# Down products of the last two chunks tile by tile, and the next rows' transposes ahead of the first finished tile

### What does this kernel compute?

```python
xn = layernorm(x)                                   # x: 2 x 1024 x 512, float32
Wr[i, j] = w[0, i] * dv0 ** (j - i)                 # for j >= i, else 0
Wc[i, j] = w[1, j] * dv1 ** (j - i)
attn = einsum('bes,st->bet', xn, Wr + Wc) + bias
probs = softmax(xn @ gate_w); top_w, top_idx = top_k(probs, 2); top_w /= sum(top_w)
# tokens sorted by expert (8 experts, D = 512, M = 1792)
h = silu(ragged_dot(rows, w1)) * ragged_dot(rows, w3)
ffn = sum over k of top_w * unsort(ragged_dot(h, w2))
out = x + attn + ffn
```

### What was edited?

Of chunk 5's down products, all but the last two tiles go first (with more than two tiles); then come the five transposes in a row, each with the waits it had; then tile by tile what is left of chunk 5 and the whole of chunk 6, so that one tile after another is finished. Chunk 5's buffers are reported as used ahead of the last tile's chunk 6. The other chunks keep their order.

```diff
--- before.py
+++ after.py
@@ -1227,39 +1227,33 @@
                 pe.reg_add(bank_free, bank_free, 1)
                 pe.reg_add(all_g, all_g, 1)
 
-            def down(c, n_tiles, tokens, n_units, blocks):
-
-
-                v_hi, v_lo = w2_hi[W2_BUF[c]], w2_lo[W2_BUF[c]]
-                h_hi, h_lo = gT_hi[c % 2], gT_lo[c % 2]
+            def gT_of(n_units):
+
                 pe.reg_add(chunk_gT, chunk_gT, n_units)
                 pe.wait_ge(gT_ready, chunk_gT)
-                for j in reversed(range(n_tiles)):
-                    if j == TPS - 1 and tail_of(tokens):
-                        if MP - 1 in blocks:
-
-                            for q in range(2 * MP):
-                                k, h = divmod(q, 2)
-                                at_d = k * D + h * D // 2
-                                last = pe.matmul(out_ps[j][q * SHORT:(q + 1) * SHORT, 0:D // 2], g_tail[c % 2][:, k, :],
-                                                 raw2[c][:, at_d:at_d + D // 2], start=(c == 0), stop=(c == NCH - 1),
-                                                 tile_position=(0, q * SHORT))
-                            if c == NCH - 1:
-                                last.then_inc(out_full, 1)
-                        continue
+
+            def down_tile(c, j, tokens):
+                if j == TPS - 1 and tail_of(tokens):
+
+                    for q in range(2 * MP):
+                        k, h = divmod(q, 2)
+                        at_d = k * D + h * D // 2
+                        last = pe.matmul(out_ps[j][q * SHORT:(q + 1) * SHORT, 0:D // 2], g_tail[c % 2][:, k, :],
+                                         raw2[c][:, at_d:at_d + D // 2], start=(c == 0), stop=(c == NCH - 1),
+                                         tile_position=(0, q * SHORT))
+                else:
+                    v_hi, v_lo = w2_hi[W2_BUF[c]], w2_lo[W2_BUF[c]]
+                    h_hi, h_lo = gT_hi[c % 2], gT_lo[c % 2]
                     rows = min(P, tokens - j * P)
-                    for k in blocks:
+                    for k in range(MP):
                         part = slice(k * D, (k + 1) * D)
                         for i, (lhs, rhs) in enumerate(((h_hi, v_hi), (h_hi, v_lo), (h_lo, v_hi))):
                             last = pe.matmul(out_ps[j][0:rows, :], lhs[:, k, j * P:j * P + rows], rhs[:, part],
                                              start=(c == 0 and k == 0 and i == 0),
                                              stop=(c == NCH - 1 and k == MP - 1 and i == 2))
-                    if c == NCH - 1 and k == MP - 1:
-                        last.then_inc(out_full, 1)
-                if c < NCH - 1:
-                    last.then_inc(chunk_used, 2 if c == 0 else 1)
-                elif k == MP - 1:
-                    pe.reg_add(tiles, tiles, n_tiles)
+                if c == NCH - 1:
+                    last.then_inc(out_full, 1)
+                return last
 
             def superblock(s, n_tiles, tokens, mark):
                 n_units = len(units_of(0, tokens))
@@ -1272,20 +1266,18 @@
                         pe.wait_ge(xT_ready, s * TPS + TPS)
                     for unit in units_of(step, tokens):
                         up(step, *unit)
-                    if step > 0:
+                    if 0 < step < NCH - 1:
 
                         pe.wait_ge(lo2_done, s * NCH + (step + RAW_CREDIT))
                         if step == 1:
 
                             pe.wait_ge(y_ready, tiles)
-                        down(step - 1, n_tiles, tokens, n_units, range(MP))
-
-
-
-                pe.wait_ge(lo2_done, s * NCH + (NCH + RAW_CREDIT))
-                for n in range(TPS):
-                    if n == 2:
-                        down(NCH - 1, n_tiles, tokens, n_units - 1, range(MP - 1))
+                        gT_of(n_units)
+                        for j in reversed(range(n_tiles)):
+                            last = down_tile(step - 1, j, tokens)
+                        last.then_inc(chunk_used, 2 if step == 1 else 1)
+
+                def next_rows(n):
                     pe.wait_ge(gathered[TPS - 1 - n], s * 16 + 32)
 
                     if n == 0:
@@ -1297,7 +1289,26 @@
                     else:
                         pe.wait_ge(xT_ready, s * TPS + (TPS + n - 2))
                     turn(turn_bank(tokens, n), xg[TPS - 1 - n], xT_full, 1)
-                down(NCH - 1, n_tiles, tokens, 1, range(MP - 1, MP))
+
+
+
+                order = list(reversed(range(n_tiles)))
+                early = order[:-2] if n_tiles > 2 else order
+                pe.wait_ge(lo2_done, s * NCH + (NCH - 1 + RAW_CREDIT))
+                gT_of(n_units)
+                for j in early:
+                    last = down_tile(NCH - 2, j, tokens)
+                for n in range(TPS):
+                    next_rows(n)
+                pe.wait_ge(lo2_done, s * NCH + (NCH + RAW_CREDIT))
+                gT_of(n_units)
+                for j in order:
+                    if j not in early:
+                        last = down_tile(NCH - 2, j, tokens)
+                    if j == 0:
+                        last.then_inc(chunk_used, 1)
+                    down_tile(NCH - 1, j, tokens)
+                pe.reg_add(tiles, tiles, n_tiles)
 
             superblock_loop(pe, "pe", superblock, aligned=False, hinted=True)
 
```

### What did one profiled run look like?

How to read it: one execution, slowest core, us unless ns; L and a number is a source line. 1 busy time by engine, 2 the same in 40 slices (tenths; PEclk the granted TensorE clock), 3 DMA queues, 4 the chain that set the end, 5 groups by cost and what they waited for, 6 DMA issues and landing times.

```text
span 1069.9 us, 17138 instructions
## 1 busy us (share of the span) xinstructions
PE 1023.0 (96%) x5990; PEld 889.1 (83%) x5991; DVE 502.2 (47%) x792; ACT 393.6 (37%) x639; POOL 347.4 (32%) x258
## 2 busy tenths in 40 slices
PE   3489999999999999999999999999999999999995
PEld 2279999888888888989889898899998888888884
DVE  7754535335443536444353444445353353635452
ACT  5414333433343323432334333442334332343323
POOL 4133411445123512334124431135212451234323
PEclk9669999999999999999999999999999999999998
DMA  7766234542274434543165340653405443454424
GB/s 280 251 206 205 68 119 138 102 167 69 71 206 91 126 118 137 106 161 94 46 191 100 113 138 1 196 100 118 128 26 174 101 126 118 138 118 147 138 77 94
DMA packets 101039, 136.44 MB, mean 128 GB/s; under 512 B 9473, under 2 KB 70145, under 8 KB 100929
## 3 DMA queue, kind: packets, MB, share of 16 engines
q1 hardware_dynamic: 88304, 106.27, 30.4%
q0 software_dynamic: 12688, 29.57, 13.8%
HBM read 118.18 MB, written 21.83 MB: 131 GB/s over the span
## 4 chain that ended last, share of the span: by engine, by line
PE 94%; DVE 3%; ACT 1%; issue 1%; DMA 0%; ACTq 0%; DVEq 0%
PE up_ps L1223 60%; PE out_ps L1254 29%; PE up_ps L1126 2%; PE out_ps L1244 1%; PE out_ps L1187 1%; ACT xn L709 1%; DVE dv L852 0%; DMA dv<-_L_attn_decay_value_dram 0%; ACT xnT L689 0%; DVE pick_rest L961 0%; DVE stats L861 0%; PE out_ps L1148 0%; DVE pick_lane L970 0%; PE out_ps L1157 0%; DVE xnT L883 0%
## 5 line engine op out<-in xcount | busy, mean ns | idle before, releaser
L1223 PE MATMUL up_ps<-xT_hi,w_hi 128*128 128x272 f32 (+1 forms) x1344 | 433.2, 322 | 1.4 <-DVE xT_lo L1026 1.4
L1223 PE MATMUL up_ps<-xT_lo,w_hi 128*128 128x272 f32 (+1 forms) x1344 | 433.3, 322 | 0.0
L1223 PE MATMUL up_ps<-xT_hi,w_lo 128*128 128x272 f32 (+1 forms) x1344 | 433.2, 322 | 0.0
L567 POOL TENSOR_TENSOR w_lo<-w_raw,w_hi 128x1024 fp32r<-128x1024 f32 x57 | 151.7, 2662 | 539.0 <-ACT w_hi L754 539.0
L1223 PEld LDWEIGHTS up_ps<-xT_hi,w_hi 128*128 128x128 f32 x1344 | 253.2, 188 | 20.1 <-DVE xT_lo L1026 1.8
L1223 PEld LDWEIGHTS up_ps<-xT_lo,w_hi 128*128 128x128 f32 x1344 | 253.1, 188 | 18.2
L1223 PEld LDWEIGHTS up_ps<-xT_hi,w_lo 128*128 128x128 f32 x1344 | 253.0, 188 | 17.6
L1101 DVE TENSOR_TENSOR g<-up_ps,silu 128x272 f32<-128x272 f32 (+2 forms) x168 | 85.3, 508 | 291.7 <-PE up_ps L1223 291.7
L788 ACT ACTIVATE gT_hi<-g 128x272 fp32r<-128x272 f32 (+2 forms) x168 | 82.2, 489 | 356.7 <-DVE g L1101 356.7
L1254 PE MATMUL out_ps<-w_hi,gT_hi 128*128 128x512 f32 x448 | 178.7, 399 | 0.0
L1254 PE MATMUL out_ps<-w_hi,gT_lo 128*128 128x512 f32 x448 | 174.8, 390 | 0.0
(11 more groups left out here) (154 smaller groups left out, 535.8 us busy)
## 6 DMA issues: line engine op xcount, KB each, us to landing
w_raw<-in_L_ffn_w_dram SPq DMA_DIRECT2D x177, 512.0 KB, 5.6
xs<-in_L_attn_x_dram SPq DMA_DIRECT2D x8, 512.0 KB, 7.0
xn_rows<-xn SPq DMA_DIRECT2D x16, 256.0 KB, 2.2
base_x<-xn_rows SPq DMA_DIRECT2D x16, 256.0 KB
out_dram<-base_sum POOLq DMA_DIRECT2D x16, 256.0 KB, 5.6
slot_w<-token_weights,scatter_ids POOLq DMA_INDIRECT x48, 2.3
x_rows<-xn_rows,gather_ids POOLq DMA_INDIRECT x40, 5.5
out_dram<-x_rows,scatter_ids POOLq DMA_INDIRECT x36, 5.3
```

Source lines behind the costliest of these rows:

```text
L567: pool.tensor_tensor(w2_lo[W2_BUF[c]][:, :], raw2[c][:, :], w2_hi[W2_BUF[c]][:, :].bitcast(F32), ALU.subtract).then_inc(lo2_done, 1)
L1223: last = pe.matmul(bank[:, 0:n], lhs[:, block], rhs[:, k, first:first + n], start=(i == 0), stop=(i == 3 * DC - 1))
```

### How long did it take before?

| | |
|---|---|
| median of three runs | 1071.51 us |
| profiled execution: time, span | 1071.56 us, 1069.9 us |
| PE (TensorE) busy | 1023.0 us (96%) |
| DVE (VectorE), ACT (ScalarE), POOL (GpSimd) busy | 502.2, 393.6, 347.4 us |
| share of PE in the chain that ended last | 94% |
| of it L1223 (up), L1254 (down), L1126 (transposes) | 60%, 29%, 2% |
| scatters (L652) on POOL | x32, 50.1 us |

### What happened to the run time?

The edit cost 0.76% of the run time.

| | before | after |
|---|---|---|
| median | 1070.78 us (4 runs) | 1078.35 us (4 runs) |
| ratio | | 1.0076, 95% interval 1.0060 to 1.0091 |
| profiled span | 1069.9 us | 1077.4 us |

A forecast was written before the change was run, and what follows sets the result against it. The prediction took TensorE to bound the loop and summed 1071.5 + 11.2 (waits at transposes) - 3.6 (shorter end) - 0.6 (fewer switches) = 1078.5 us, between 1074.0 and 1081.5.

The forecast's parts named there:

- TensorE bounds the loop and the change removes no work: At both kinds of superblock boundary TensorE's chain of waits has no gap; the change moves work there and removes none.
- A wait at the fourth transpose, and a short one at the fifth, 11.2 us in all: Eight boundaries: fourth transpose waits for the first's bank, 1.7 us plus 0.15 (512 tokens), about 0.95 with fifth (544).
- The 190.3: In a 544-token superblock, the time the fourth transpose is due, against its bank free at 191.0.
- The wait's cause: ScalarE splits the next weights ahead of the copies: At the boundaries, ScalarE splits the next chunk's weights before its first copy, so the first tile's bank is freed late.
- Fewer switches between transposes and matmuls save 0.6 us: On TensorE, fewer switches between transposes and matmuls may give another 0.6 us, an estimate.
- The end is 3.6 us shorter: Kernel's end: last scatter starts 1.8 us after its matmul instead of 5.4 us after the last matmul, saving 3.6 us.
- 1078.5 us: Whole kernel: predicted time, between 1074.0 and 1081.5 us; slower by over 0.2% given 0.81.
- the start: The time of 1071.5 us to which the forecast added its wait and from which it took its gains.

### Why was the prediction right, and where it was not?

The main cause, shown: TensorE, which bounded the loop without a gap, now waits in each of the eight superblocks for the bank that the fourth transpose writes. The trace lists 8.3 us of idle time there, none before. With the fourth and fifth transposes moved behind 2.77 us of down matmuls or more, and nothing else changed, the wait was gone and the kernel took 1068.42 us instead of 1078.35.

**TensorE bounds the loop and the change removes no work.** Right: between the first two boundaries it took 103.4 us before and after.

**A wait at the fourth transpose, and a short one at the fifth, 11.2 us in all.** The sum was close. Idle time of 1.53 us in a 512-token and 0.54 us in a 544-token superblock, and 0.38 us more in the two transposes behind it (1.25 us instead of 0.87), make 4 x 1.90 + 4 x 0.92 = 11.3 us. Split between the two transposes it was off: the fourth was given 1.7 and 0.7 us and waited less, the fifth 0.15 us, and the two cost 0.38 us more. The forecast sum is also a little larger than its own terms: in the 544-token superblock, the fourth transpose due at 190.3 against a bank free at 191.0, and 0.15 us for the fifth, make 0.85 us and not 0.95, so that the eight come to 10.8 us. The 190.3 also rests on 2.72 us for the 12 down matmuls behind the short tile, which take 2.94 us before and 2.95 us after.

**The wait's cause: ScalarE splits the next weights ahead of the copies.** This step failed for half the superblocks. In the 544-token ones ScalarE began the first copy 0.02 us after the first tile's transposes ended (188.75), so the split, over at 188.68, was just out of the way; the bank's round trip, 0.45 us of transposes, 0.61 us on ScalarE and 0.70 us on VectorE, 1.85 us with the gaps, is simply longer than the 1.31 us of three transposes. With the five transposes in a row behind all of chunk 5's down products, where ScalarE stood ready 1.60 us ahead, TensorE still waited 0.54 us eight times and the kernel took 1078.74 us. With the copies put ahead of the splits in the changed kernel the idle time fell from 8.3 to 4.3 us: the splits add about 1 us in the 512-token superblocks, no more. The prediction's durations held the round trip too, which is why its sum came out.

The Trainium skill, Perfetto Trace Analysis, section Optimizing Tensor Performance, asks that independent matmul groups rotate through PSUM banks so that the copy-out of one overlaps the next group's matmuls. The trace agrees: three banks in rotation suffice here with 2.77 us of other matmuls in between, and do not with none.

**Fewer switches between transposes and matmuls save 0.6 us.** This estimate was too large. A boundary grew by 0.89 us where the waits were 0.92 us, and by 1.85 us where they were 1.90 us; over eight that is about 0.3 us.

**The end is 3.6 us shorter.** The mechanism was right as far as the scatters go, and the term too large. The last scatter did start 3.8 us sooner relative to the last matmul (5.38 us behind it before, 1.60 us now), but the end of the span came only 2.65 us sooner (11.91 us behind the last matmul, now 9.26). The step that failed is that the scatters alone set the end. Before, they did: the last scatter, started at 1063.37, had landed at 1069.47 of 1069.9, and ScalarE's last instruction was over at 1068.08. Now the last scatter has landed at 1075.43, and the span ends at 1077.4. GpSimd, which issues the scatters, also runs through its superblock loop for six empty superblocks: before it had done so at 1068.61, ahead of the landing, now from 1069.52 to 1076.98, and it goes on to the closing barrier at 1077.03 without waiting for the scatters. ScalarE's last instruction, behind its branches out of the loop, starts 7.70 us after the last scaled tile and is over at 1076.88. The instructions of the loop's head (L622) and of the barrier (L119), after; POOLq and ACTq are the instructions that do not count as busy, so the profile's chain that ended last, which ends on ScalarE, leaves GpSimd's passes out:

```profile
L622 POOLq ALU_OP  x7: 32/35/35, 1069.5 to 1076.9; - x7
L119 ACTq EVENT_SEMAPHORE  x2: 17/17/17, 1076.9 to 1077.3; - x2
L119 POOLq COMPARE_BRANCH  x1: 38/38/38, 1077.0 to 1077.0; - x1
```

**1078.5 us.** Measured 1078.35. The measured terms are 11.3 - 0.3 - 2.65 = 8.3 us, or a ratio of 1.0078, against 1.0076 measured. That the totals are 0.15 us apart is partly luck. The forecast was 7.0 us more than 1071.5 us; the ratio makes it 8.1 us more than the 1070.78 us that the kernel before takes over four runs. The gains were put too high and so was the start, and the two errors largely cancel.

### What carries over to other kernels?

When work is moved away from between two uses of a buffer, compare the buffer's round trip (write, copy out, free) with what is left between the uses: 1.85 us against 1.31 us cost 0.54 us here even with idle copiers, and a copier that has other work queued ahead adds to it. On an engine without gaps each such wait counted nearly in full here and came back in every pass, while a gain in the last pass's tail comes once: 11 us against 2.65 us. Such a gain also ends where another engine's program ends later: the last scatter started 3.8 us sooner, and 2.65 us were gained. The order that keeps both, the first three transposes together and the other two behind finished tiles, had the gain without the wait: 1068.42 us, a ratio of 0.9984 to the kernel before (0.9970 to 0.9998).

### What did the runs show of the hardware that was not expected?

- ScalarE's way out of its loop is long: in the chain after, two pieces of "issue", 3.63 and 3.11 us, stand between branch and register instructions of 0.02 to 0.3 us ahead of its last instruction, and from the last scaled tile to that instruction it was 9.04 us before, 7.70 us after, and 7.50 to 9.85 us in the experiments. The Trainium skill, Runtime: NRT & Kernel Launch, section Instruction fetch mechanics, says that a taken branch to a target outside the fetched pages waits for a DMA of that page; the trace has instruction-queue transfers in this stretch (q14, 8 packets from 1062 us on), but no run here ties them to those pieces.
- The second transpose behind a wait costs too: the eight matmuls took 1.25 or 1.26 us instead of 0.87 us in every kernel that had the wait. VectorE frees a bank each 0.6 us (three subtractions in 1.89 us), and the four transposes of a tile take 0.44 us; the difference is 0.16 us of the 0.38 us. Another 0.16 us is overlap: without a wait a transpose starts 0.16 us before the one ahead of it ends in the trace, and behind the wait it does not. The cause of the last 0.06 us was not sought.
